# Small-tile work regrouped, row statistics spread, and strips reordered between two attention phases

### What is the reference?

```python
# layer 0: global attention
x = x + L0(_gn(x), ...)     # qkv = xs @ Wqkv + bqkv; 8 heads of 64; softmax(q k^T / 8) v; @ Wout + bout
# layer 1: deformable attention in 16 windows of 8x8 pixels
xn = (x - mu) / jnp.sqrt(var + 1e-06) * ln_w + ln_b               # over the channels
q  = einsum('bgihw,goi->bgohw', xg, wq)                           # 8 groups of 64
t  = gelu(conv(q, off_dw_w, stride 4) + off_dw_b)
off = tanh(einsum('bchw,oc->bohw', t, off_pw_w)) * 4              # 4 points per window and group
kv = grid_sample(xp, vgrid);  k = wk kv;  v = wv kv
pos = qgrid - kvgrid;  bias = sign(pos) * log1p(abs(pos))
bias = relu(bias @ cpb_w1.T + cpb_b1)                             # 2 -> 128
bias = relu(bias @ cpb_w2.T + cpb_b2)                             # 128 -> 128
bias = bias @ cpb_w3.T + cpb_b3                                   # 128 -> 1
out = softmax(q k^T / 8 + bias) v;  out = w_out out + b_out
x = x + L1(_gn(x), ...)
```

### What was edited?

The third MLP layer of step v-2 now follows the first layer of step v+1, and `H2` grows from four units to six, the two more in memory that is unused then (`H2X`). The 128x128 transposes of pixels and channels become pairs of 64-row ones in two banks, and the copies behind them put the halves in place. The row statistics go into every other unit, and the normalising of the rows into units 21 to 28. At the end of the stage both first projections go ahead of the first strips, and the second strips behind the first scores; VectorE makes the low part of the keys before the first results.

```diff
@@ -136,6 +136,7 @@
         WVS = at("out_weights", [P, CT, C], AT_QK + 16384)
         MS = at("point_outputs", [P, CT, C], AT_QK + 24576)
         MW = at("window_outputs", [P, 4, C], AT_PT)
+        H2X = at("mlp_hidden_more", [P, 2, HW], AT_PT + 8192)
         WO0 = at("wo0_halves", [P, 2, CT, C], AT_PT, F32R)
         WOR = at("wo_raw", [P, CT, C], AT_OT + 8192)
         WOS = at("wo_split", [P, 2, CT, C], AT_A, F32R)
@@ -380,6 +381,18 @@
             for part in range(2):
                 eng.wait_ge(rows_in[part], 192 * count)
 
+        def h2_unit(u):
+            return H2[:, u % 6] if u % 6 < 4 else H2X[:, u % 6 - 4]
+
+        def pixel_halves(ap):
+            return ap.rearrange("p b (t r c) -> p (b t) r c", t=CT, r=2)
+
+        def from_halves(ap):
+            return ap.rearrange("p (r x c) -> p x r c", r=2, c=D)
+
+        def channel_halves(t):
+            return A[:, t].rearrange("p (x r c) -> p x r c", r=2, c=D)
+
         def h2_bank(c):
             return (TB[:, 0], TB[:, 1], MB)[c % 3]
 
@@ -825,8 +838,11 @@
                 dst = (TB_ALL, OM_ALL)[n % 2] if i else slot(("tp", n, i))
                 for s in range(2):
                     for t in range(CT):
-                        mm = pe.transpose(dst[:, 512 * s + P * t:512 * s + P * (t + 1)],
-                                          A[:, t, P * (2 * n + s):P * (2 * n + s + 1)], IDENT[:])
+                        for r in range(2):
+                            rows = slice(D * r, D * r + D)
+                            c0 = 512 * r + D * (CT * s + t)
+                            mm = pe.transpose(dst[:, c0:c0 + D], A[rows, t, P * (2 * n + s):P * (2 * n + s + 1)],
+                                              IDENT[rows, rows])
                 if i:
                     mm.then_inc(tpx_full[n % 2], 1)
                 else:
@@ -836,7 +852,11 @@
                 pe.wait_ge(xp_done, i + 1)
                 wait_free(pe, ("tc", t, i))
                 for r in range(PXT):
-                    mm = pe.transpose(slot(("tc", t, i))[:, P * r:P * (r + 1)], XP[:, r, P * t:P * (t + 1)], IDENT[:])
+                    for h in range(2):
+                        rows = slice(D * h, D * h + D)
+                        c0 = 512 * h + D * r
+                        mm = pe.transpose(slot(("tc", t, i))[:, c0:c0 + D], XP[rows, r, P * t:P * (t + 1)],
+                                          IDENT[rows, rows])
                 filled(mm, ("tc", t, i))
 
             def queries(i):
@@ -882,7 +902,7 @@
                         pe.wait_ge(h2_done[w], j * UNITS + 2 * v + 2)
                     for s in range(4):
                         mm = pe.matmul(OB[32 * s:32 * s + 32, :], W3Z[:, 31 - v:63 - v],
-                                       H2[:, (2 * v + s // 2) % 4, 512 * (s % 2):512 * (s % 2) + 512],
+                                       h2_unit(2 * v + s // 2)[:, 512 * (s % 2):512 * (s % 2) + 512],
                                        start=(v == 0), stop=(v == WIN - 1), skip_group_check=True)
                     mm.then_inc(l3_done, 1)
 
@@ -906,11 +926,12 @@
                 for v in range(1, WIN):
                     if v + 1 < WIN:
                         mlp1(v + 1)
-                    mlp2(2 * v, 0)
-                    mlp2(2 * v, 1)
-                    mlp2(2 * v + 1, 0)
-                    mlp3(v - 1)
-                    mlp2(2 * v + 1, 1)
+                    if v >= 2:
+                        mlp3(v - 2)
+                    for u in (2 * v, 2 * v + 1):
+                        for w in range(2):
+                            mlp2(u, w)
+                mlp3(WIN - 2)
                 if i is not None:
                     channel(0, i)
                 mlp3(WIN - 1)
@@ -1039,12 +1060,12 @@
                     turn_probabilities(i - 1)
                     if i + 1 < B:
                         first_pair(0, i + 1)
+                        first_pair(1, i + 1)
                     window_outputs(0, i - 1)
-                    if i + 1 < B:
-                        first_pair(1, i + 1)
-                    window_outputs(1, i - 1)
                 if i + 1 < B:
                     scores(0, i + 1)
+                if i:
+                    window_outputs(1, i - 1)
             offsets(B - 1)
             turn_weights(B - 1)
             for f in range(2):
@@ -1144,7 +1165,7 @@
                     relu1(n)
                     if i is not None:
                         act.wait_ge(tpx_full[0], 2 * (i - 1) + n + 1)
-                        act.activation(XP[:, 4 * n:4 * n + 2].rearrange("p b c -> p (b c)"), TB_ALL,
+                        act.activation(pixel_halves(XP[:, 4 * n:4 * n + 2]), from_halves(TB_ALL),
                                        ACT.Copy).then_inc(tpx_done[0], 1)
                 act.wait_ge(x2_out, 64 * min(j + 2, B))
                 for u in range(UNITS):
@@ -1152,12 +1173,12 @@
                         relu1(u + 2)
                         relu1(u + 3)
                     act.wait_ge(h2_full[0], j * UNITS + u + 1)
-                    if u >= 4:
-                        act.wait_ge(l3_done, j * WIN + u // 2 - 1)
-                    act.activation(H2[:, u % 4, 0:512], h2_bank(2 * u), ACT.Relu, bias=B2[:, 0:1])\
+                    if u >= 6:
+                        act.wait_ge(l3_done, j * WIN + u // 2 - 2)
+                    act.activation(h2_unit(u)[:, 0:512], h2_bank(2 * u), ACT.Relu, bias=B2[:, 0:1])\
                         .then_inc(h2_done[0], 1)
-                    if i is not None and 14 <= u < 22:
-                        normalise_rows(u - 14, i)
+                    if i is not None and 21 <= u < 29:
+                        normalise_rows(u - 21, i)
 
             def bias_rows(j):
                 act.wait_ge(l3_done, j * WIN + WIN)
@@ -1272,7 +1293,7 @@
                     ins.then_inc(gnorm_act, 1)
                 for n in ((0, 2) if not i else ()):
                     wait_full(act, ("tp", n, i))
-                    freed(act.activation(XP[:, 2 * n:2 * n + 2].rearrange("p b c -> p (b c)"), slot(("tp", n, i)),
+                    freed(act.activation(pixel_halves(XP[:, 2 * n:2 * n + 2]), from_halves(slot(("tp", n, i))),
                                          ACT.Copy), ("tp", n, i))
                 if i:
                     mlp(i - 1, i)
@@ -1284,7 +1305,7 @@
                     high("k", 2, 4, 1, k_hi)
                 for t in (1, 3):
                     wait_full(act, ("tc", t, i))
-                    freed(act.activation(A[:, t], slot(("tc", t, i)), ACT.Identity, scale=LNWT[:, t:t + 1],
+                    freed(act.activation(channel_halves(t), from_halves(slot(("tc", t, i))), ACT.Identity, scale=LNWT[:, t:t + 1],
                                          bias=LNBT[:, t:t + 1]), ("tc", t, i))
                 query(0, i)
                 query(1, i)
@@ -1456,7 +1477,7 @@
 
             def pixel_rows(n, i):
                 dve.wait_ge(tpx_full[1], 2 * (i - 1) + n // 2 + 1)
-                dve.tensor_copy(XP[:, 2 * n:2 * n + 2].rearrange("p b c -> p (b c)"), OM_ALL).then_inc(tpx_done[1], 1)
+                dve.tensor_copy(pixel_halves(XP[:, 2 * n:2 * n + 2]), from_halves(OM_ALL)).then_inc(tpx_done[1], 1)
 
             def row_stats(r, i):
                 if r % 2 == 0 and i:
@@ -1480,7 +1501,8 @@
 
             def affine(t, i):
                 wait_full(dve, ("tc", t, i))
-                freed(dve.tensor_scalar(A[:, t], slot(("tc", t, i)), LNWT[:, t:t + 1], LNBT[:, t:t + 1], ALU.mult, ALU.add),
+                freed(dve.tensor_scalar(channel_halves(t), from_halves(slot(("tc", t, i))), LNWT[:, t:t + 1],
+                                        LNBT[:, t:t + 1], ALU.mult, ALU.add),
                       ("tc", t, i))
 
             def convolve_mult(n):
@@ -1600,18 +1622,18 @@
                         low1(u + 2)
                         low1(u + 3)
                     dve.wait_ge(h2_full[1], j * UNITS + u + 1)
-                    if u >= 4:
-                        dve.wait_ge(l3_done, j * WIN + u // 2 - 1)
-                    dve.tensor_scalar(H2[:, u % 4, 512:1024], h2_bank(2 * u + 1), B2[:, 0:1], 0.0, ALU.add, ALU.max)\
+                    if u >= 6:
+                        dve.wait_ge(l3_done, j * WIN + u // 2 - 2)
+                    dve.tensor_scalar(h2_unit(u)[:, 512:1024], h2_bank(2 * u + 1), B2[:, 0:1], 0.0, ALU.add, ALU.max)\
                         .then_inc(h2_done[1], 1)
                     if i is not None:
-                        if u < PXT:
-                            ins = row_stats(u, i)
-                            if u == PXT - 1:
+                        if u < 2 * PXT and u % 2 == 0:
+                            ins = row_stats(u // 2, i)
+                            if u == 2 * PXT - 2:
                                 after = mark(ins)
-                        if u == PXT + 1:
+                        if u == 2 * PXT:
                             row_means(after)
-                        if u == PXT + 4:
```

(8 more changed lines are left out.)

### What does the profiler show before the change?

One profiled execution on the slowest core, in us unless ns is written; L12 is line 12 of the kernel. 1 busy time (PEld: TensorE's weight loads), 2 busy tenths in 40 slices (PEclk: granted clock), 3 DMA queues, 4 the chain that ended last, 5 costly groups with the idle time before them and its releaser, 6 DMA issues.

```text
span 3057.7 us, 59737 instructions
## 1 busy us (share of the span) xinstructions
PE 2820.7 (92%) x24696; PEld 1962.0 (64%) x24696; DVE 2210.2 (72%) x2934; ACT 1657.9 (54%) x2429; POOL 196.7 (6%) x157
## 2 busy tenths in 40 slices
PE   6999799999999999999999999999999999997858
PEld 4676577756766577665677567675676656765434
DVE  5676587587875787767876778768787587775756
ACT  2563466374663656535664556537566275653534
POOL 0000011000200002000020001100020000200300
PEclk9999899999999999999999999999999999999968
DMA  5233023311235022340124211232123401114030
GB/s 198 65 74 111 28 46 105 118 60 44 62 91 166 8 61 58 105 145 21 50 59 147 94 42 46 76 138 69 44 58 95 158 16 55 38 24 158 14 106 28
DMA packets 149598, 235.79 MB, mean 77 GB/s; under 512 B 78609, under 2 KB 97556, under 8 KB 145460
## 3 DMA queue, kind: packets, MB, share of 16 engines
q1 hardware_dynamic: 148468, 219.39, 23.2%
q10 hardware_dynamic: 864, 12.58, 1.2%
HBM read 177.08 MB, written 54.84 MB: 76 GB/s over the span
## 4 chain that ended last, share of the span: by engine, by line
PE 71%; DVE 12%; DMA 6%; ACT 4%; issue 4%; SPq 2%; another core or an unknown queue 0%; DVEq 0%; POOL 0%; ACTq 0%
PE banks L695 12%; PE banks L635 10%; PE banks L664 10%; PE banks L682 8%; PE banks L625 6%; PE banks L874 5%; PE banks L737 4%; PE banks L884 4%; PE banks L875 3%; PE banks L876 3%; DMA point_outputs_dram<-point_outputs 3%; DVE neg_max L1411 2%; ACT exps L1092 2%; DVE exps_turned L1420 2%; PE banks L847 2%
## 5 line engine op out<-in xcount | busy, mean ns | idle before, releaser
L1411 DVE TENSOR_REDUCE neg_max<-banks 128x1 f32<-128x1024 f32 x512 | 601.8, 1217 | 96.1 <-PE banks L664 95.4
L1092 ACT ACTIVATE exps<-banks,neg_max 128x1024 f32<-128x1024 f32 x512 | 567.2, 1114 | 43.6 <-DVE neg_max L1411 42.6
L1102 ACT ACTIVATE exps_turned<-banks 128x1024 f32<-128x1024 f32 x256 | 262.5, 1026 | 543.8 <-PE banks L682 539.8
L1420 DVE COPY exps_turned<-banks 128x1024 f32<-128x1024 f32 x256 | 313.2, 1223 | 261.5 <-PE banks L682 255.1
L664 PE MATMUL banks<-qk_halves 64*128 64x512 f32 x3072 | 434.6, 415 | 68.1 <-ACT exps L1092 50.5
L695 PE MATMUL banks<-exps_turned,values 128*64 128x256 f32 x4096 | 479.8, 384 | 0.8 <-issue 0.8
L682 PEld LDWEIGHTS banks<-ident,exps 64*128 64x128 f32 x8192 | 311.4, 140 | 194.5 <-issue 167.2
L682 PE MATMUL banks<-ident,exps 64*128 64x64 f32 x8192 | 366.8, 229 | 25.5 <-DVE exps_turned L1420 24.4
L664 PEld LDWEIGHTS banks<-qk_halves 64*128 64x128 f32 x3072 | 293.5, 190 | 119.0 <-issue 83.5
L695 PEld LDWEIGHTS banks<-exps_turned,values 128*64 128x64 f32 x4096 | 279.7, 137 | 138.0 <-issue 4.0
L1589 DVE SCALAR_TENSOR_TENSOR qk_halves<-banks,qk_halves 128x1024 fp32r<-128x1024 f32 x256 | 301.7, 1218 | 88.2 <-ACT qk_halves L1141 88.0
(11 more groups left out here) (183 smaller groups left out, 3346.0 us busy)
## 6 DMA issues: line engine op xcount, KB each, us to landing
wqk_ring<-wqk_split SPq DMA_DIRECT2D x62, 512.0 KB, 4.5
wo_halves<-wo_split_dram SPq DMA_DIRECT2D x8, 2048.0 KB, 7.8
exps_turned<-in_x SPq DMA_DIRECT2D x32, 512.0 KB, 6.0
x_dram<-exps SPq DMA_DIRECT2D x32, 512.0 KB, 2.6
exps_turned<-x_dram SPq DMA_DIRECT2D x32, 512.0 KB, 6.2
out<-exps_turned SPq DMA_DIRECT2D x32, 512.0 KB, 2.9
recips_b<-recips_dram SPq DMA_DIRECT2D x240, 64.0 KB, 3.5
x_image<-in_x SPq DMA_DIRECT2D x14, 1024.0 KB, 6.9
```

The source lines that it names most:

```text
L1092: freed(act.activation(PB[:, 2 * h + n % 2], slot(("s", m, i)), ACT.Exp, bias=NM[:, m:m + 1], accum_out=SS[:, m:m + 1]), ("s", m, i))
L1411: dve.tensor_reduce(NM[:, m:m + 1], slot(("s", m, i)), AX.X, ALU.max, negate=True).then_inc(mx, 1)
L1420: dve.tensor_copy(PT[:, n // 2 % 2, 1, :, P * j:P * j + P].rearrange("p k (r q) -> p k r q", r=2), TB.rearrange("p r (k q) -> p k r q", k= ...
```

### What were the times without the change?

| | |
|---|---|
| measured time, median of 3 | 3061.41 us (3054.13 to 3062.18) |
| the profiled execution's own time | 3059.49 us, span 3057.7 us, mean granted clock 0.967 |
| busy over the span | PE 2820.7 us (92%), DVE 2210.2 us (72%), ACT 1657.9 us (54%), POOL 196.7 us (6%) |
| 985.00 to 1011.80 us (MLP begins) | PE 23.56, DVE 23.63, ACT 17.00 of 26.80 us; clock 0.87 |
| 1011.80 to 1061.40 us (MLP goes on) | PE 49.44, DVE 40.22, ACT 36.59 of 49.60 us; clock 1.00 |
| 1061.40 to 1103.00 us (end of the stage, next scores) | PE 36.68, DVE 28.90, ACT 16.32 of 41.60 us; clock 0.96 |
| full transposes, eight (the pieces of the chain at 1059.43, 1061.43 and 1063.84) | 0.87, 1.04 and 1.06 us |
| second-layer matmul of 512 columns that follows another one (pieces of L874, L875 and L876 in the chain) | 0.23 us |
| half transposes, sixteen (most pieces of L682) | 0.64 us |
| ScalarE in an MLP step that normalises rows (1021.42 to 1025.90) | 4.48 us, instructions back to back |

### What was predicted before the run?

TensorE, VectorE and ScalarE take turns as the limit between attention phases, with TensorE's order setting the MLP's pace. MLP 27, transposes 8 and stage end 15 sum to 50 us, less some hidden by ScalarE: 3061 - 47 = 3014 us (2988 to 3044).

### Faster or slower?

Faster: a run takes 1.7% less time than it did.

The changed kernel takes 3008.56 us (median of 4 runs, 3003.94 to 3018.58) against 3061.8 us before. The ratio is 0.9833, with a 95% interval of 0.9811 to 0.9856, or 51 us less. The profiled execution took 3018.58 us, the slowest of the four. Its six full attention phases, summed, are 9.6 us longer than before (1261.3 against 1251.7 us), with single odd waits of 2 to 3 us in them.

The account below looks back on a forecast made before the run.

Parts of the forecast that it names:

- The main cause: MLP: third layer beside the first saves one of two 0.43 us matmuls, 0.20 us a step, 1.4 us an image.
- which MLP steps gain: MLP: about seven steps gain 0.2 us; four row-normalising steps keep 4.48 us, the first four are VectorE's at 4.76 us.
- Spreading the statistics: First four MLP steps: statistics in every other unit leave VectorE about 4.16 us, gaining about 0.5 us each, 2.0 us.
- The transposes: Pixel and channel transposes: half ones 0.64 us against 0.9 us, 2 us an image, about half on the path: 8 us.
- The end of the stage: Stage end: scores start about 2 us sooner, strips fill TensorE's hole; 2 to 3 us for six images, 15 us.
- its clock part: Stage end: strips in TensorE's wait for the exps may keep its clock up; counted within the 15 us.
- The strongest way to the other side: Three product banks too few in the MLP, 0.3 us a step; later row maxima, 1 us an image: 3100 us; slower 0.04.

### Why was the prediction right, and which sizes were off?

The forecast was 3014 us (2988 to 3044), faster. The measured time is 3008.56 us.

**The main cause was named and under-sized.** The third MLP layer stands beside the first, so a step has one return from small tiles to full ones instead of two. The full matmul behind such a return takes 0.43 us against 0.23 us for the others, and a step fell from 4.48 to 4.27 us, at a granted clock of 1.00 in both. With the third layer alone put back, one step earlier and in the middle of the second layer, the kernel took 3044.42 us and the step was 4.48 us again: 32 of the 51 us, though a transfer landed 0.69 us an image later in that trace. With the third layer in that middle place but as late as in the change, it took 3033.19 us, which puts the place alone at 26 us. The prediction had about 13 us for it. A step before had four changes of tile shape (full, third, full, first, full), and now it has three. The Trainium skill, "TensorEngine Tiling (Array Packing)", Key Properties, says that changing the tiling mode, not just the tile, drains the engine. By that rule the change between first and third layer still costs. The trace fits it but doesn't price it: from the last matmul of the first layer to the next start it is 0.31 us, whether the third layer or a full matmul follows.

**The term that was mis-sized: which MLP steps gain.** The prediction gave 0.2 us to about seven steps of an image, since it held ScalarE full at 4.48 us in the four steps that normalise rows, and VectorE in the first four. In fact the twelve steps behind the start-up all became shorter: ten are 4.27 us, some with normalising in them, and two of those that normalise rows 4.37 and 4.38 us. Instructions back to back on ScalarE in a TensorE step of 4.48 us did not mean that ScalarE needed 4.48 us. With the normalising in its old units those steps took at most 4.39 us. The last third layers, behind these twelve steps, have one return fewer as well: from the fourth block of first layers to the last third layer, 14 third layers moved out of the middle save 2.89 us an image, and the last MLP, which has no normalising, gains in the same way (4.27 us a step). In the three steps ahead of that no gain of the place is shown. That stretch became 1.32 us shorter (17.71 to 16.39 us), but it holds one block of the third layer fewer, about 1.2 us, which went behind it.

**Spreading the statistics was over-sized and has another reason.** The row statistics went from every unit to every other one. The prediction read VectorE's 4.76 us as the length of four TensorE steps, 2.0 us an image. In the kernel before only two steps of an image were longer (4.62 and 4.73 us in image 2), 0.4 us together. In the changed kernel, where TensorE's step is 4.27 us, the old units of statistics and normalising cost 1.27 us an image in the trace, and 3017.16 us in time. So both together are worth 8 us, against 14 us forecast, and most of it comes up only because the third layer moved.

**The transposes came out at the size forecast, 8 us, in part by luck.** With full 128x128 transposes put back the kernel took 3022.5 us, 8 us by the ratio. The prediction took full ones at 0.9 us, where the rows before have 0.87, 1.04 and 1.06 us, and put half of the eight groups on the path. In fact full channel transposes took 1.02 to 1.06 us and half ones 0.65 to 0.71 us, so a group saves more than was forecast, but fewer are on the path. The traces have 0.58 us an image behind the MLP (3.17 against 3.75 us) and 0.39 us in the first channel transposes at its end (62.43 against 62.82 us). At the MLP's start, ScalarE's third first-layer copy came 7.91 us after the first pixel transpose, and 7.67 us before the change. What it waits for there is mostly a DMA that empties its target (in five of six images before, three of six now), so the faster pixel transposes gain nothing up to that point. The Trainium skill, "TensorEngine Tiling (Array Packing)", PSUM Bottleneck, warns that tiling speeds up TensorE but not the emptying of PSUM. The trace agrees behind the MLP, where the last channel transposes still wait for ScalarE's 1.14 us copy.

**The end of the stage was right in its order and over-sized, and its clock part is not shown (15 us forecast).** Both projections now go ahead of the output strips, and the second strips behind the first scores. The first scores start 2.15 us sooner behind the queries (16.50 to 14.35 us). VectorE's results now stand ahead of the row maxima, which costs 0.50 us of that, so the second scores start 1.66 us sooner, 10 us for six images. With the old order put back the kernel took 3023.11 us: 10 us as well. The forecast also held that the strips would keep the clock up. In the 16 us behind the start of the scores, six images together had 34 us at a granted clock of 0.5 (1.2 GHz) before, 10 us in the changed kernel and 20 us with the old order put back. But the other five kernels with the new order had 14 to 31 us, and in one of them, the late third layer in its old place, the second scores took 2.93 us in all six images, as mostly before. So the 10 us of the changed kernel's profile can't be put down to the order. Nor can the 0.56 us by which its first transposes come sooner behind the first scores (8.06 to 7.50 us), since the other five have 7.78 to 8.58 us.

**The strongest way to the other side did not come about.** It was that three product banks would be too few for twelve second-layer matmuls in a row. They were enough: from 1016 to 1041 us TensorE was busy 25.00 of 25.00 us. The two more hidden units, part of the same change, were not needed either (3011.8 us without them, at the same ratio).

The total came nearer than its terms. The third layer brought 26 to 32 us instead of 13, and spreading and the end of the stage 8 and 10 instead of 14 and 15 us, which cancels in part. The four parts taken back alone add up to 52 to 58 us against 51 us together, which is within what the intervals leave. By the times alone the three small parts are each hardly clear of zero; their sizes rest on the traces.

### What carries over to other kernels?

Count the changes between small and full tiles in a loop that TensorE fills, and put blocks of small tiles side by side: one return to full tiles fewer per step, at 0.20 us, was worth 0.9% of a 3 ms kernel. An engine whose instructions lie back to back within another engine's step is not shown to be full; take the sum of its own work from where it sets the step. A piece of work that crosses the border between two stretches moves time from one to the other, so compare stretches that hold the same work. A stage that reaches half clock in some images and not in others, whatever the order, says nothing about the order by one trace. When the bounding engine gets faster, work on the others that was hidden comes up next, so spread it out in the same change.

### What was not expected?

- The start of the MLP hangs on a DMA. ScalarE cannot fill the second pair of first-layer rows before the point outputs have left that memory. Image 1 of the changed kernel, timeline:

```profile
622.97 1.94 ACT L1162 ACTIVATE qk_halves<-banks 128x1024 fp32r<-128x1024 f32 x2 [4.68 <-DMA point_outputs_dram<-point_outputs]
```

  The landing comes between 4.1 and 14.9 us after the issue, 13.0 us in the median. The stretch up to the fourth first layer varies between 14.75 and 17.88 us over six images of one execution, more than any part of the change gains there, and is longest in the two images in which the landing held ScalarE longest.
- Hidden rows for six units instead of four changed no steady step by more than 0.01 us. By the order of the program they can't be short either, since the third layer of step v-2 stands ahead of the matmuls whose outputs overwrite its inputs.
